# A sparse-coding kernel: the second search's only cell read out of a row on chip instead of gathered

## The chip, the cores and the metric

The kernel runs on one core of a Trainium2 chip. The metric is the device time of one execution in microseconds; the time before is a median of three runs. A core has five engines with a program each, which meet through semaphores: TensorE (PE, matrix multiplications), VectorE (DVE), ScalarE (ACT), GpSimd (POOL) and SyncE (SP). Here GpSimd issues the indirect DMAs (gathers) and the adds to the output, and SyncE the plain loads and stores.

## The reference

Two residual layers over a batch of 16 images of 64 channels, 128 x 128. `_gn` is a group normalisation with 32 groups.

```python
x = x + circular_conv3x3(_gn(x), L0_conv_weight)
x = x + L1(_gn(x), L1_conv_dictionary)

# L1: each patch of 4 x 4 x 64 channels (1024 numbers) is coded by 5 of 512 normalised atoms
D = dictionary / norm(dictionary);  X = patches;  G = D.T @ D + 1e-5 * eye
h = h_bar = (D.T @ X).T
for k in range(1, 6):
    index = argmax(abs(h * ~mask));  mask[index] = True
    if k > 1:
        G_stack = G[I, index]                    # the cells: new atom against earlier ones
        w = solve_triangular(L, G_stack)         # one more row of the Cholesky factor
        L = [[L, 0], [w, sqrt(clip(1 - sum(w * w), 1e-5))]]
    I = I + [index]
    x_stack = solve(L.T, solve(L, h_bar[I]))
    h = h_bar - x_stack @ G[I]                   # the rows: the chosen atoms against all 512
coeffs[I] = x_stack;  out = D @ coeffs           # put back into the image
```

## The kernel before

An image has 1024 patches: eight tiles of 128, one patch to a partition, in two groups of four tiles. A group is searched five times. One search (`search`, on VectorE) takes the maximum of each tile's 512 scores (L1105), finds its place (L1114), writes the atom's number (`which`, L1117) and sign, and from it the addresses of its cells in the Gram matrix (`cell`, L1123). A cell is the product of the new atom with one chosen before, so the search k (counted from 0) has k cells in each tile and 4k in a group. In HBM lie the Gram matrix twice: as single cells (`gram_rows`) and as rows of 512 with a large negative number on the diagonal (`marked_rows`).

GpSimd waits for the addresses, gathers the cells one by one into `v` (`find_cells`, L778), then the new atom's row for each of the four tiles into `u` (`find_rows`, L794). VectorE computes from the cells a further row of a triangular factor (`factor_row`, L1153 to L1185: `nl`, the squares, the pivot, its reciprocal `rd`, the amplitude `na`), makes the rows that arrived orthogonal to the kept ones (`project`, L1245) and subtracts them from the correlation h (L1254). ScalarE makes scores out of h (L969), and the next search can begin. After the fifth search `coefficients` solves backwards for the five numbers `xc`.

Two groups are interleaved on every engine so that one can wait while the other computes. A period of the program is ten searches, `UNITS = ((1,0,0),(2,1,3),(1,0,1),(2,1,4),(1,0,2),(1,1,0),(1,0,3),(1,1,1),(1,0,4),(1,1,2))`, with (images back, group, search k). A longer head (18 searches) and tail (32) stand around eleven such periods. All other work is placed into this frame by hand-written tables: `VECTOR_PLAN` names, for each of 16 slots a search, the steps of algebra ("al"), the additions into coefficient planes ("ce": a test for equality, L1002, and a multiply-add, L1010), the additions of an atom ("pk", L1023: the fourth tile of a group is reconstructed out of five atoms' rows, scaled by the coefficients) and the parts of the normalisation ("gn", L1037 to L1070, whose last copies `shift`). `ADD_PLAN` places GpSimd's fetches of atoms ("get", L817) and adds to the output ("add", L802, which waits until ScalarE has evicted the reconstruction), `SCALAR_PLAN` ScalarE's work, and TensorE's order is written out in `head`, `period` and `tail`: convolutions, correlations with the atoms, transposes of the planes ("turn"), reconstructions ("recon"), the two averages of the statistics (L1372) and the bias (L1377).

In the last image, cells of one group's searches are read otherwise: `read_cells` compares a row of the numbers 0 to 511 (`count`) with the new atom's number, multiplies by a kept row and sums, on VectorE (L1141). Each such operation gives one cell of 128 patches.

## Time and profile before

| | |
|---|---|
| median of three runs | 3295.68 us (3295.4 to 3302.02) |
| the profiled execution | 3296.47 us, span 3294.3 us |
| TensorE's mean granted clock | 0.934 of full speed |
| VectorE, GpSimd and TensorE busy | 79%, 63%, 87% |
| ten middle periods | from 700 to 2588.99 us, 188.9 us each |

In the lists of instructions below, a time in brackets is idle time of the engine just before the instruction, with what ended it. "issue" is time in which it waited for nothing that the profile shows.

### The profile page before, as it was taken

To read this page: it belongs to the slowest core of one execution; us is meant where nothing else is said; L and a number is where in the kernel's file an instruction comes from. 1 tells how busy PE (TensorE), PEld (TensorE's weight loads), DVE (VectorE), ACT (ScalarE), POOL (GpSimd) and SP (SyncE) were. 2 spreads that over 40 slices of the span, in tenths; PEclk is the share of its full clock that TensorE was granted. 3 is DMA by queue.
4 is the path that set the end of the run, shared out by engine and by line. 5 is a ranking of instruction groups with operands and counts; after the bars stand their busy time and mean duration, and the time that the engine had idled before them with its cause. 6 is when DMAs were issued, how large, how long until landed. Compare 5 with 4: busy or idle time off the path is not lost.

```text
span 3294.3 us, 34009 instructions
## 1 busy us (share of the span) xinstructions
PE 2872.8 (87%) x9552; PEld 1315.8 (40%) x9552; DVE 2594.3 (79%) x6666; ACT 1786.3 (54%) x2995; POOL 2091.0 (63%) x2005
## 2 busy tenths in 40 slices
PE   4998879899989899989999989999999998986456
PEld 1343334344434344444434444444434434443233
DVE  1246887887888788888978888888878988888884
ACT  4456554746556465646646564655646564454232
POOL 0035666667767776676766676776776667767752
PEclk9998989999999999999999999999999999998778
DMA  4434535545556454654656454555645463544344
GB/s 148 143 101 169 200 121 177 160 142 172 157 182 199 160 159 134 198 169 152 184 172 183 142 183 144 174 158 186 199 156 156 141 192 113 155 143 109 99 119 96
DMA packets 161948, 514.31 MB, mean 156 GB/s; under 512 B 58464, under 2 KB 58720, under 8 KB 144736
## 3 DMA queue, kind: packets, MB, share of 16 engines
q0 software_dynamic: 114048, 288.08, 32.1%
q1 hardware_dynamic: 47712, 224.06, 19.0%
q8 instruction: 77, 1.26, 0.2%
q14 instruction: 111, 0.91, 0.1%
HBM read 373.58 MB, written 138.41 MB: 155 GB/s over the span
## 4 chain that ended last, share of the span: by engine, by line
POOL 37%; DVE 22%; issue 15%; PE 12%; DMA 9%; ACT 3%; POOLq 0%; ACTq 0%; DVEq 0%
POOL v L778 31%; DVE u L1245 7%; DVE idx L1114 5%; DMA u<-marked_rows,which 4%; PE gen_ps L1321 4%; POOL u L794 4%; DVE top L1105 4%; DMA atom<-atom_rows,which 3%; PE conv_ps L1391 3%; DVE h L1254 3%; DMA v<-gram_rows,cell 2%; PE gen_ps L1335 2%; POOL atom L817 1%; PE conv_ps L1398 1%; PE gen_ps L1352 1%
## 5 line engine op out<-in xcount | busy, mean ns | idle before, releaser
L778 POOL DMA_INDIRECT v<-gram_rows,cell x1256 | 1336.0, 1064 | 688.6 <-issue 360.6
L1335 PE MATMUL gen_ps<-dn,z 128*128 128x512 f32 x2048 | 926.1, 611 | 62.5 <-ACT z L900 59.6
L969 ACT ACTIVATE score<-h 128x512 f32<-128x512 f32 x640 | 384.3, 605 | 928.8 <-DVE h L1254 589.5
L1321 PE MATMUL gen_ps<-ct,dt 128*128 128x384 f32 x2048 | 766.7, 524 | 69.0 <-ACT rb L888 29.1
L1391 PE MATMUL conv_ps<-xh,wc 128*128 128x512 f32 x1536 | 731.8, 628 | 90.2 <-ACT xa L922 74.1
L794 POOL DMA_INDIRECT u<-marked_rows,which x504 | 509.0, 1010 | 188.3 <-issue 152.9
L1335 PEld LDWEIGHTS gen_ps<-dn,z 128*128 128x128 f32 x2048 | 395.3, 196 | 568.4 <-issue 495.5
L1245 DVE SCALAR_TENSOR_TENSOR u<-u,nl 128x512 f32<-128x512 f32 x748 | 515.4, 746 | 75.0 <-DMA u<-marked_rows,which 73.6
L1321 PEld LDWEIGHTS gen_ps<-ct,dt 128*128 128x128 f32 x2048 | 397.5, 205 | 383.7 <-issue 162.6
L1105 DVE MAX8 top<-score 128x8 f32<-128x512 f32 x640 | 420.5, 688 | 109.9 <-ACT score L969 99.5
L1391 PEld LDWEIGHTS conv_ps<-xh,wc 128*128 128x128 f32 x1536 | 300.3, 201 | 466.0 <-issue 464.9
L1114 DVE FIND_INDEX8 idx<-h 128x8 uint32<-128x520 f32 x640 | 434.2, 692 | 0.0
L1254 DVE SCALAR_TENSOR_TENSOR h<-u,na,h 128x512 f32<-128x512 f32 x504 | 353.8, 744 | 8.9 <-DMA u<-marked_rows,which 8.6
L1400 PE MATMUL conv_ps<-xh,wq 64*64 64x512 f32 x1536 | 359.3, 597 | 0.0
L1398 PE MATMUL conv_ps<-xh,wq 64*64 64x512 f32 x1536 | 359.2, 597 | 0.0
L900 ACT ACTIVATE z<-xa,fac 128x512 f32<-128x512 f32 x256 | 293.0, 1254 | 58.1 <-PE gen_ps L1335 49.9
L888 ACT ACTIVATE rb<-gen_ps 128x512 f32<-128x512 f32 x256 | 268.8, 1105 | 89.9 <-PE gen_ps L1323 72.0
L1010 DVE SCALAR_TENSOR_TENSOR ce<-hot,xc,ce 128x512 f32<-128x512 f16 x384 | 276.6, 746 | 13.5 <-ACT ce L869 6.7
L922 ACT ACTIVATE xa<-conv_ps,shift 128x1024 f32<-128x1024 f32 x128 | 141.6, 1106 | 185.4 <-PE conv_ps L1400 185.3
L817 POOL DMA_INDIRECT atom<-atom_rows,which x160 | 168.3, 1052 | 57.9 <-issue 46.9
L1398 PEld LDWEIGHTS conv_ps<-xh,wq 64*64 64x64 f32 x1536 | 102.0, 131 | 238.5 <-issue 238.5
L1023 DVE SCALAR_TENSOR_TENSOR atom<-atom,xc 128x1024 f32<-128x1024 f32 x128 | 163.4, 1276 | 28.0 <-DMA atom<-atom_rows,which 23.0
(122 smaller groups left out, 2056.6 us busy)
## 6 DMA issues: line engine op xcount, KB each, us to landing
xh<-x_paired SPq DMA_DIRECT2D x128, 650.0 KB, 4.9
y_rows<-xa SPq DMA_DIRECT2D x64, 1024.0 KB, 9.1
y_rows<-rb POOLq DMA_DIRECT2D x64, 1024.0 KB
xs<-x_pairs SPq DMA_DIRECT2D x120, 512.0 KB
v<-gram_rows,cell POOLq DMA_INDIRECT x1256
u<-marked_rows,which POOLq DMA_INDIRECT x504, 4.2
xa<-x_pairs SPq DMA_DIRECT2D x4, 1024.0 KB, 8.0
atom<-atom_rows,which POOLq DMA_INDIRECT x160, 8.8
```

Of the source, the lines that this page charges most:

```text
L778: pool.indirect_dma_start(v[:, g, k - 1, j, t:t + 1], None, cells, bass.IndirectOffsetOnAxis(ap=cell[:, g, k // (KMAX - 1), j, t:t + 1], a ...
L794: pool.indirect_dma_start(kept(img, g, k, t), None, marked, bass.IndirectOffsetOnAxis(ap=which[:, img % CO_RING, g, k, t:t + 1], axis=0))\
L969: act.activation(score[t % 2][:], h[:, g * T + t, 0:ATOMS], ACT.Abs).then_inc(score_ready[g], 1)
L1105: dve.max(top8[:, t, :], score[t % 2][:]).then_inc(top_found[g], 1)
L1114: dve.max_index(idx8[:, t, :], h[:, g * T + t, ATOMS:HW], h[:, g * T + t, :]).then_inc(located[g], 1)
L1245: dve.scalar_tensor_tensor(kept(img, g, k, t), kept(img, g, j, t), nl[:, g, k - 1, j, t:t + 1], kept(img, g, k, t), ALU.mult, ALU.add).the ...
L1254: dve.scalar_tensor_tensor(hh, kept(img, g, k, t), na[:, img % 2, g, k, t:t + 1], hh, ALU.mult, ALU.add)\
L1321: pe.matmul(to[:, 0:TURNED * P], dt_[:, a, d, :], ct[:, g % CT_RING, a, :], start=(a == 0), stop=(a == NA - 1))
L1335: last = pe.matmul(to[:], z[:, t % 2, d // PATCH, d % PATCH, :], dn[:, d, :], start=(d == 0), stop=(d == ND - 1))
L1391: pe.matmul(conv_ps[:, a], wc[:, tap, a * CIN:a * CIN + P], rows[:, a + 1:a + 2 * CP:2, tap:tap + W], start=(tap == 0), stop=False)
L1398: pe.matmul(conv_ps[above, a], wq[second, tap, :], rows[second, a:a + 2 * CP - 1:2, tap:tap + W], start=False, stop=(tap == TAPS - 1))
L1400: last = pe.matmul(conv_ps[below, a], wq[first, tap, :], rows[first, a + 2:a + 2 * CP + 1:2, tap:tap + W], start=False, stop=(tap == TAPS ...
```

## The change

In the second search of each group (k = 1) there is one cell in each tile: the product of the second atom with the first. The first atom's row lies on chip in `u`, since nothing has been projected out of it. The change reads this cell out of that row on VectorE, with the comparison that the last image uses already. The addresses of the cell are not written, its four gathers are not issued, and GpSimd's gathers of the rows wait for `which` itself. Four reads become four more steps of the second search's algebra (nine, before five); they write what they don't need into one buffer, `junk`, and each waits for the one before. The places of all steps in the tables for VectorE, ScalarE and GpSimd, TensorE's order and the use of its result banks are new. The sequence of searches is as it was.

```diff
+READ = {1: 1}
+GATHERED = [k - READ.get(k, 0) for k in range(KMAX)]
+CELLS = T * sum(GATHERED[:KMAX - 1])
+CELL_STEPS = [k for k in range(1, KMAX) if GATHERED[k] > 0]
...
 VECTOR_PLAN = {
-    63: [(1, ("al", 0, 1, 3)), (2, ("ce", 0, 0, 0)), (1, ("al", 0, 1, 1))],
+    62: [(1, ("al", 0, 1, 7))],
...
 ADD_PLAN = {
-    0: [(3, ("get", 1, 3)), (3, ("get", 1, 4))], 1.5: [(2, ("get", 0, 0)), (2, ("get", 0, 1)), (2, ("get", 0, 2))],
-    2.5: [(3, ("add", 0, 1))], 5.5: [(3, ("add", 1, 0)), (2, ("get", 0, 3)), (2, ("get", 0, 4))],
-    6.5: [(3, ("add", 1, 1))], 7: [(2, ("get", 1, 0))],
-    7.5: [(2, ("get", 1, 1)), (2, ("get", 1, 2)), (2, ("add", 0, 0))],
+    -1: [(3, ("get", 1, 3))], 0.5: [(3, ("add", 0, 0)), (3, ("get", 1, 4))], 2: [(3, ("add", 0, 1))],
+    2.5: [(2, ("get", 0, 0)), (2, ("get", 0, 1)), (2, ("get", 0, 2))], 5: [(2, ("get", 0, 3))],
+    5.5: [(2, ("get", 0, 4)), (3, ("add", 1, 0))], 6.5: [(2, ("get", 1, 0))],
+    7: [(2, ("get", 1, 1)), (2, ("get", 1, 2)), (3, ("add", 1, 1))],
 }
...
             def find_rows(img, g, k):
-                if k == 0:
-                    pool.wait_ge(which_ready[g], at(img, KMAX, 1))
+                if k not in CELL_STEPS:
+                    pool.wait_ge(which_ready[g], at(img, KMAX, k + 1))
...
                 for n, (back, g, k) in enumerate(order):
-                    if k > 0:
+                    if k in CELL_STEPS:
                         find_cells(i - back, g, k)
...
             def read_cells(img, g, k):
...
+                    if k == 1:
+                        for t in range(T):
+                            dve.wait_ge(row_loaded[g][t], at(img, 16 * (KMAX - 1), 16))
                     for t in range(T):
+                        m = (img * GROUPS + g) * T + t
+                        if m:
+                            dve.wait_ge(cell_read, m)
+                        dve.scalar_tensor_tensor(junk[:], count[:], which[:, img % CO_RING, g, k, t:t + 1],
+                                                 kept(img, g, k - 1, t), ALU.is_equal, ALU.mult,
+                                                 accum_out=v[:, g, k - 1, k - 1, t:t + 1]).then_inc(cell_read, 1)
                         yield
...
             def period(i):
...
                 average(i, 1)
-                recon(i - 3, 1, 6)
+                average(i + 1, 0)
                 recon(i - 3, 1, 7)
-                average(i + 1, 0)
-                turn(i - 2, 0, 1)
+                bias(i + 1, (i + 1) % 2)
+                correlate(i, 0)
                 turn(i - 2, 0, 2)
+                correlate(i, 1)
                 recon(i - 2, 0, 0)
+                convolve(i + 1, 0)
                 recon(i - 2, 0, 1)
-                bias(i + 1, (i + 1) % 2)
-                convolve(i + 1, 0)
                 recon(i - 2, 0, 2)
                 recon(i - 2, 0, 3)
-                correlate(i, 0)
-                correlate(i, 1)
                 correlate(i, 2)
+                correlate(i, 3)
```

On GpSimd, in a middle period, from the cells of group 1's fourth search to those of its fifth (`cell_found0` and `cell_found1` tell that a group's addresses are written, `which_ready0` that its atoms are). Before:

```order
L778 DMA v<-gram_rows,cell 128x1 [waits cell_found1]
L778 DMA v<-gram_rows,cell 128x1 x11
L794 DMA u<-marked_rows,which 128x512 x4
L817 DMA atom<-atom_rows,which 128x1024 [waits recon_done,which_ready0]
L817 DMA atom<-atom_rows,which 128x1024 [waits atom_step,which_ready0] x2
L778 DMA v<-gram_rows,cell 128x1 [waits cell_found0]
L778 DMA v<-gram_rows,cell 128x1 x3
L794 DMA u<-marked_rows,which 128x512 x4
L802 DMA y_rows<-rb 128x2048 [waits x1_out1,recon_out]
L778 DMA v<-gram_rows,cell 128x1 [waits cell_found1]
L778 DMA v<-gram_rows,cell 128x1 x15
```

And of the change:

```order
L799 DMA v<-gram_rows,cell 128x1 [waits cell_found1]
L799 DMA v<-gram_rows,cell 128x1 x11
L815 DMA u<-marked_rows,which 128x512 x4
L823 DMA y_rows<-rb 128x2048 [waits x1_out1,recon_out]
L815 DMA u<-marked_rows,which 128x512 [waits which_ready0]
L815 DMA u<-marked_rows,which 128x512 x3
L838 DMA atom<-atom_rows,which 128x1024 [waits recon_done,which_ready0]
L838 DMA atom<-atom_rows,which 128x1024 [waits atom_step,which_ready0] x2
L799 DMA v<-gram_rows,cell 128x1 [waits cell_found1]
L799 DMA v<-gram_rows,cell 128x1 x15
```

The four gathers of group 0's second search are gone from between the atom fetches and the 16 gathers; its rows wait for the atoms, and the add to the output stands ahead of these rows, the fetches behind them.

On VectorE, around the fifth search of group 1, whose cells are written by the row that ends in 128x16; `v_loaded0` tells that the cells of group 0 have landed. Before:

```order
L1254 SCALAR_TENSOR_TENSOR h<-u,na,h 128x512 [waits row_step1] x2
L1105 MAX top<-score 128x8 [waits score_ready1] x2
L1162 SCALAR_TENSOR_TENSOR nl<-v,rd 128x4 [waits alg_step0,v_loaded0,signed0]
L1105 MAX top<-score 128x8 [waits score_ready1] x2
L1109 TENSOR_TENSOR h<-top,plus_minus 128x4x8 [waits top_found1]
L1114 MAX_INDEX idx<-h 128x8 [waits aimed1] x4
L1117 TENSOR_TENSOR which<-idx 128x4 [waits located1]
L1119 TENSOR_TENSOR pos<-idx 128x4
L1123 SCALAR_TENSOR_TENSOR cell<-which 128x16 [waits which_ready1]
L1128 SCALAR_TENSOR_TENSOR hsel<-pos,h 128x4 [waits signed1]
```

And of the change:

```order
L1126 MAX top<-score 128x8 [waits score_ready1] x4
L1130 TENSOR_TENSOR h<-top,plus_minus 128x4x8 [waits top_found1]
L1135 MAX_INDEX idx<-h 128x8 [waits aimed1] x4
L1138 TENSOR_TENSOR which<-idx 128x4 [waits located1]
L1140 TENSOR_TENSOR pos<-idx 128x4
L1145 SCALAR_TENSOR_TENSOR cell<-which 128x16 [waits which_ready1]
L1179 SCALAR_TENSOR_TENSOR junk,v<-count,which,u 128x512 [waits cell_read] x3
L1200 SCALAR_TENSOR_TENSOR nl<-v,rd 128x4 [waits alg_step0,cell_read]
L1205 TENSOR_TENSOR ss<-nl,v 128x4 [waits alg_step0]
L1215 TENSOR_SCALAR dd<-ss 128x4 [waits alg_step0]
```

The first row of the second search's algebra (`nl`) stood between the maxima and waited for gathered cells. Now three reads follow the handoff of 16 cells, and `nl` follows them; the first of the four reads stands further ahead, before the projection of group 1.

On VectorE, at the fourth search of group 0, whose cells are the 128x12; `atom_loaded2` and `atom_loaded3` tell that an atom's row has landed. Before:

```order
L1254 SCALAR_TENSOR_TENSOR h<-u,na,h 128x512 [waits signed1,row_loaded1_0]
L1254 SCALAR_TENSOR_TENSOR h<-u,na,h 128x512 [waits signed1,row_loaded1_1]
L1162 SCALAR_TENSOR_TENSOR nl<-v,rd 128x16 [waits solve_step]
L1254 SCALAR_TENSOR_TENSOR h<-u,na,h 128x512 [waits signed1,row_loaded1_2]
L1254 SCALAR_TENSOR_TENSOR h<-u,na,h 128x512 [waits signed1,row_loaded1_3]
L1167 TENSOR_TENSOR sq_last<-nl,v 128x16 [waits solve_step]
L1172 TENSOR_REDUCE ss_last<-sq_last 128x4 [waits solve_step]
L1023 SCALAR_TENSOR_TENSOR atom<-atom,xc 128x1024 [waits atom_step,atom_loaded2]
L1177 TENSOR_SCALAR dd_last<-ss_last 128x4 [waits solve_step]
L1002 TENSOR_SCALAR hot<-count,which 128x512 [waits plane_step]
L1010 SCALAR_TENSOR_TENSOR ce<-hot,xc,ce 128x512 [waits plane_step,first_plane]
L1023 SCALAR_TENSOR_TENSOR atom<-atom,xc 128x1024 [waits atom_step,atom_loaded3]
```

And of the change:

```order
L1126 MAX top<-score 128x8 [waits score_ready0] x2
L1044 SCALAR_TENSOR_TENSOR atom<-atom,xc 128x1024 [waits atom_step,atom_loaded2]
L1126 MAX top<-score 128x8 [waits score_ready0] x2
L1215 TENSOR_SCALAR dd_last<-ss_last 128x4 [waits solve_step]
L1130 TENSOR_TENSOR h<-top,plus_minus 128x4x8 [waits top_found0]
L1135 MAX_INDEX idx<-h 128x8 [waits aimed0] x4
L1219 RECIPROCAL rd<-dd_last 128x4 [waits solve_step]
L1138 TENSOR_TENSOR which<-idx 128x4 [waits located0]
L1140 TENSOR_TENSOR pos<-idx 128x4
L1145 SCALAR_TENSOR_TENSOR cell<-which 128x12 [waits which_ready0]
L1150 SCALAR_TENSOR_TENSOR hsel<-pos,h 128x4 [waits signed0]
L1291 SCALAR_TENSOR_TENSOR h<-u,na,h 128x512 [waits signed1,row_loaded1_0]
```

The addition of one atom stands now between the maxima ahead of the 12 cells; before, both stood behind them, ahead of the maxima of group 1. The second is still behind.

## Rows read from the trace of the kernel before

**Rows 1.** Page, part 1: busy time, share of the span and instructions
```profile
PE 2872.8 (87%) x9552; PEld 1315.8 (40%) x9552; DVE 2594.3 (79%) x6666; ACT 1786.3 (54%) x2995; POOL 2091.0 (63%) x2005
```

**Rows 2.** Page, part 4: the chain that ended last, by engine and by line
```profile
POOL 37%; DVE 22%; issue 15%; PE 12%; DMA 9%; ACT 3%; POOLq 0%; ACTq 0%; DVEq 0%
POOL v L778 31%; DVE u L1245 7%; DVE idx L1114 5%; DMA u<-marked_rows,which 4%; PE gen_ps L1321 4%; POOL u L794 4%; DVE top L1105 4%; DMA atom<-atom_rows,which 3%; PE conv_ps L1391 3%; DVE h L1254 3%; DMA v<-gram_rows,cell 2%; PE gen_ps L1335 2%; POOL atom L817 1%; PE conv_ps L1398 1%; PE gen_ps L1352 1%
```

**Rows 3.** Windows, four legs: length, busy of five engines, PE clock, DMA share, GB/s
```profile
1677.35:1719.84 42.49, 38.92 (x146) 16.34 (x146) 33.73 (x83) 23.68 (x35) 30.05 (x28) 0.95 0.68 219
1719.84:1770.66 50.82, 50.82 (x180) 22.46 (x180) 43.86 (x110) 37.65 (x70) 36.43 (x35) 0.97 0.48 133
1770.66:1814.30 43.64, 37.67 (x128) 19.86 (x127) 37.01 (x108) 23.02 (x43) 29.30 (x29) 0.88 0.71 224
1814.30:1867.28 52.98, 49.67 (x153) 22.60 (x155) 44.57 (x118) 26.30 (x40) 35.41 (x34) 0.97 0.38 112
```

**Rows 4.** Timeline, VectorE's cell instructions: start, duration, engine, line, operation
```profile
1719.84 0.17 DVE L1123 SCALAR_TENSOR_TENSOR cell<-which 128x16 uint32<-128x16 uint32 x1
1738.09 0.15 DVE L1123 SCALAR_TENSOR_TENSOR cell<-which 128x8 uint32<-128x8 uint32 x1
...
1814.30 0.17 DVE L1123 SCALAR_TENSOR_TENSOR cell<-which 128x16 uint32<-128x16 uint32 x1
1833.21 0.15 DVE L1123 SCALAR_TENSOR_TENSOR cell<-which 128x8 uint32<-128x8 uint32 x1
```

**Rows 5.** Timeline, GpSimd in the same period; in brackets its idle time before
```profile
1720.29 1.05 POOL L778 DMA_INDIRECT v<-gram_rows,cell  x1 [4.51 <-DVE cell L1123]
...
1741.88 0.94 POOL L778 DMA_INDIRECT v<-gram_rows,cell  x1 [0.30 <-issue]
...
1787.19 0.95 POOL L794 DMA_INDIRECT u<-marked_rows,which  x1 [0.30 <-issue]
...
1834.34 2.90 POOL L778 DMA_INDIRECT v<-gram_rows,cell  x1 [0.30 <-issue]
```

**Rows 6.** Page, part 5, the gathers: busy us, mean ns, idle before
```profile
L778 POOL DMA_INDIRECT v<-gram_rows,cell x1256 | 1336.0, 1064 | 688.6 <-issue 360.6
```

**Rows 7.** Timeline, VectorE's stalls and atom additions
```profile
212.73 0.16 DVE L1162 SCALAR_TENSOR_TENSOR nl<-v,rd 128x4 f32<-128x4 f32 x1 [6.75 <-DMA v<-gram_rows,cell]
...
1715.20 0.16 DVE L1162 SCALAR_TENSOR_TENSOR nl<-v,rd 128x4 f32<-128x4 f32 x1 [1.30 <-issue]
...
1775.93 1.28 DVE L1023 SCALAR_TENSOR_TENSOR atom<-atom,xc 128x1024 f32<-128x1024 f32 x1 [1.99 <-DMA atom<-atom_rows,which]
...
1779.50 1.34 DVE L1023 SCALAR_TENSOR_TENSOR atom<-atom,xc 128x1024 f32<-128x1024 f32 x1 [1.10 <-DMA atom<-atom_rows,which]
...
1797.52 0.16 DVE L1070 COPY shift<-conv_ps 128x1 f32<-128x1 f32 x1 [2.59 <-PE conv_ps L1377]
```

**Rows 8.** The last image's reads, L1141: count, ns minimum/median/maximum, first and last start
```profile
L1141 DVE SCALAR_TENSOR_TENSOR junk_sums<-count,which,u x12: 737/742/751, 3157.5 to 3221.5; 128x512 bf16<-128x512 f16 x12
L1141 DVE DVE_READ_ACCUMULATOR junk_sums<-count,which,u x12: 74/78/82, 3158.2 to 3222.1; 128x1 f32 x12
```

**Rows 9.** Timeline, VectorE: one pair of plane work ahead of the cells at 1738.09
```profile
1736.03 0.81 DVE L1002 TENSOR_SCALAR hot<-count,which 128x512 f16<-128x512 f16 x2
1736.77 1.40 DVE L1010 SCALAR_TENSOR_TENSOR ce<-hot,xc,ce 128x512 f32<-128x512 f16 x2
```

**Rows 10.** Page, part 6, the row gathers: last number is us from issue to landing
```profile
u<-marked_rows,which POOLq DMA_INDIRECT x504, 4.2
```

**Rows 11.** Windows, gathers of cells alone: length, GpSimd busy, PE clock, DMA, GB/s
```profile
1650.80:1663.30 12.50, 4.72 (x5) 1.00 0.42 147
1720.20:1726.50 6.30, 5.00 (x5) 0.81 0.34 68
```

**Rows 12.** Timeline, TensorE's two averages
```profile
1775.39 0.39 PE L1372 MATMUL conv_ps<-mv,avg 128*128 128x5 f32 x2 [0.80 <-ACT mv L692]
...
1784.22 0.59 PE L1372 MATMUL conv_ps<-mv,avg 128*128 128x5 f32 x2 [2.96 <-DVE fac L1046]
```

More of the change, by code:

```diff
@@ L65 @@
 ROWS = T * sum(range(KMAX - 1))
-CELLS = T * sum(range(KMAX - 1))
-FORWARD = [max(0, 2 * (k - 1)) for k in range(KMAX)]
+READ = {1: 1}
+GATHERED = [k - READ.get(k, 0) for k in range(KMAX)]
+CELLS = T * sum(GATHERED[:KMAX - 1])
+FORWARD = [max(0, 2 * (m - 1)) for m in GATHERED]
+CELL_STEPS = [k for k in range(1, KMAX) if GATHERED[k] > 0]
 FACTOR = [0, 5] + [6] * (KMAX - 2)
@@ L692, in statistics, with last_pursuit, gathered @@
                 act.activation(mv[:, n, 2:5], avg[:, P:], ACT.Copy, scale=mv[:, n, 0:1]).then_inc(gn_ready[n], 1)
-        def read_in_place(img, g, k):
+        def last_pursuit(img, g, k):
             return img == images - 1 and g == GROUPS - 1 and k > 1
+        def gathered(img, g, k):
+            return 1 if last_pursuit(img, g, k) else GATHERED[k]
         def cells_by(img, g, k):
-            return sum(T if read_in_place(img, g, n) else T * n for n in range(1, k + 1))
+            return sum(T * gathered(img, g, n) for n in range(1, k + 1))
         def steps_of(img, g, k):
-            return FACTOR[k] if read_in_place(img, g, k) else ALG_OF[k]
+            return FACTOR[k] if last_pursuit(img, g, k) else ALG_OF[k]
         def steps_by(img, g, k):
@@ L773, in find_cells @@
             def find_cells(img, g, k):
-                pool.wait_ge(cell_found[g], at(img, KMAX - 1, k))
+                pool.wait_ge(cell_found[g], at(img, len(CELL_STEPS), CELL_STEPS.index(k) + 1))
                 for t in range(T):
-                    for j in range(1 if read_in_place(img, g, k) else k):
+                    for j in range(gathered(img, g, k)):
                         pool.indirect_dma_start(
@@ L1631, in tail @@
                 recon(i - 2, 1, 1)
-                turn(i - 1, 0, 0)
                 recon(i - 2, 1, 2)
```

236 lines of the change are left out of this document (124 added, 112 removed), and 496 rows, old and new, of tables (BANKS, HEAD_SCALAR_PLAN, HEAD_VECTOR_PLAN, SCALAR_PLAN).

## The prediction

> **What bounds the kernel now.** I read the totals first [rows 1]: TensorE is busy for 87% of the span, VectorE for 79%, GpSimd for 63%. By shares alone TensorE would be the bound. The chain of waits says otherwise [rows 2]: only 12% of it is TensorE, while 37% is GpSimd, 22% VectorE and 15% "issue", the 0.30 us between two GpSimd DMA instructions. GpSimd's one-element gathers on L778 alone are 31%. So the loop "VectorE finds the atoms, GpSimd gathers cells and rows, they land, VectorE projects" sets the pace, and each group's five searches pass through it in turn.
>
> The reader can cut one steady period of an image at the instructions that write the cells, since GpSimd starts a run of gathers on each. That gives four legs [rows 3]: (b) 42.49 us, from the 12 cells of group 1's fourth search to the 16 of its fifth; (c) 50.82, to group 0's fourth; (d) 43.64, to group 0's fifth; (e) 52.98, to group 1's fourth. The sum is 189.93 us; I take this period for all eleven of the middle.
>
> Legs (c) and (e) belong to GpSimd. In (c) the cells of group 0's third search are written 18.25 us after the handoff (1738.09 against 1719.84 [rows 4]), but GpSimd comes to the first of these eight gathers only at 1741.88 [rows 5], 22.04 us after it, each gather following the one before by 0.30 us of issue. In (e) the same cells stand ready after 18.9 us (1833.21 against 1814.30), while the sixteenth gather starts at 1834.34, lasts 2.90 and frees GpSimd at 1837.24, after 22.9 us. Before the run of 16, GpSimd was idle for 4.51 us (at 1720.29): it waits for VectorE there. So legs (b) and (d) belong to VectorE and what it waits for.
>
> **What the change removes.** 128 of 1256 gathers, eight a period, at 1064 ns and 0.30 of issue each [rows 6]: 128 x 1.364 = 175 us of GpSimd's time, 10.9 a period. I cost this at almost nothing, because these four gathers run in (b) and (d), ahead of a run of 16 that starts only when VectorE has finished the next search; the 4.51 us of idling there grow instead. What was late for VectorE goes too: in (b) the multiplication on L1162 stalled 1.30 us for a cell [rows 7], and in the first image, where nothing else was there to do, 6.75 us at 212.73.
>
> **What it adds.** 128 reads on VectorE. The same operation stands in the last image: 742 ns, and 78 ns to read the accumulator [rows 8]. Each waits for the one before, so 0.82 us each, 6.6 us a period, if the wait leaves no gap; with a gap as long as two accumulator reads it would be 0.98, my upper bound. A read cannot cost less than nothing, and where it lies beside GpSimd's run it costs nothing. Queued behind the waiting read are the rest of the factor row, then the projection of the second search; the other group's search stands ahead of three (group 0) or two (group 1) of the reads.
>
> **Leg by leg.**
>
> (b): the stall of 1.30 goes, one read of 0.82 comes in just ahead of group 1's fourth projection, where its rows had been awaited. -0.5; bounds -1.3 (the read hidden) and +0.8 (the stall goes for nothing).
>
> (c): three reads, 2.5 us, now follow the handoff of 16. But the three pairs of plane work that had stood ahead of the third search's cells move behind them; a pair with its tests costs 2.06 us (1736.03 to 1738.09 [rows 9]). 18.25 + 2.5 - 6.2 = 14.6 us, against 22.04 for GpSimd: all hidden, with 7 us of cover. If that cover were gone, every microsecond would count. On the far side one addition of an atom (L1023, 1.28 us [rows 7]) is now between the maxima of group 0's fourth search, ahead of the handoff: +1.3; bounds 0 (it fills a wait for a score) and +3.3 (its row is as late as the 1.99 us that it waited before).
>
> (d): VectorE waited 1.99 and 1.10 us for atom rows, and 2.59 us for TensorE's bias before it copied the shift at 1797.52, just ahead of group 0's projection [rows 7], 26.9 us after the handoff. The first wait leaves the leg, and TensorE now reaches the bias after one reconstruction, not after two transposes and two reconstructions: the last wait should go. What is late next are the rows: GpSimd issues the first at 1787.19 [rows 5], 16.5 us after the handoff; two issues of 1.25 and a landing of 4.2 us [rows 10] give 23.2. That is -3.7; one read now stands between the maxima that follow, +0.8. Together -2.9; bounds -4.5 (the read hidden, and the landing counted from the start of the second issue) and 0 (the other wait for an atom, or the projection itself, takes it back).
>
> (e): two reads (1.6 us) and one addition more (1.3) stand ahead of the third search's cells, one pair of planes less (2.1): 18.9 + 0.8 = 19.7 us against GpSimd's 22.9. Hidden, with 3.2 us of cover: 0; bounds 0 and +2, if the reads take 1.0 us and both additions wait.
>
> Sum of a period: -0.5 + 1.3 - 2.9 + 0 = -2.1 us, times eleven -23. Ten second searches lie in the head and the tail: the first gains 6.75 less four reads of 0.82, the other nine 0.5 each: -8. Against the profiled execution's own 3296.47 us (a span of 3294.3 and 2.2 around it) that is 3265.5; the median of the runs is 0.8 lower, so the forecast is **3265 us**. GpSimd's order changes as well: two adds to the output now stand ahead of the second search's rows, and one atom fetch is earlier. They cost nothing while GpSimd idles before a run of 16, as 4.51 us show; without that, 0.95 us and the 0.30 of issue each.
>
> **One rule weighed.** Of contention the rows show this: five gathers in a stretch where VectorE runs operations on two tensors take 5.00 us, in another stretch 4.72 [rows 11], 0.06 us more each. The Trainium skill, "SBUF — State Buffer", section "Who interferes with whom", says that a VectorE operation with two SBUF inputs and a GpSimd operation that reads SBUF exclude each other for a whole instruction, the later one being blocked. By that rule, a read could stop a gather for its length, which speaks against this change; the trace agrees at most in the 0.06 us. It is rival E below.
>
> **Rivals.**
>
> B, nothing moves. The gain of (d) is given back because its other waits only shift: (b) -0.5 and (c) +1.3 make +0.8 a period, eleven times +9, with -8 at the ends 3297, less 0.8: 3296. For it: legs (c) and (e) make 104 of 190 us, and the change removes nothing from their runs of 16 + 8 gathers and 4 rows. Against it: 5.7 us of waits in (d) are real.
>
> C, TensorE stops at the averages and sets the pace: slower. Now both averages stand side by side. The second waited 2.96 us for VectorE's factor (L1046) at 1784.22, although two reconstructions lay between it and the first at 1775.39 [rows 12]. If TensorE still comes to the first at that time, it would stand from 1775.8 to 1784.2, 8.4 us instead of 2.96. That is 5.4 us more idle in a period. TensorE is busy for 50.82 of 50.82 us in (c) and for 49.67 of 52.98 in (e) [rows 3]; in (d), where it pauses, the granted clock is 0.88 and not 0.97, a mean between its levels of 1.2 and 2.4 GHz. It decides once the work lost here runs over into (c), which has no idle time left to take it: then the 5.4 count in full, and less the 2.1 of gains that is +3.3 a period, +36, less 8 at the ends: 3324 us. Against it: two more reconstructions now precede the averages, so that it arrives some 5.5 us later (the two between them took 1784.22 - 2.96 - 1775.39 - 0.39), and VectorE has one atom addition less ahead of the factor.
>
> D, GpSimd's load counts. If the 175 us weigh as L778's busy time does, of which the chain holds 31% of 3294.3, or 1021 of 1336 us, then 133 us go: 3163. For it: the chain's share. Against it: GpSimd's idling ahead of the runs of 16.
>
> E, reads block gathers. Five reads a period lie beside runs of 16; 5 x 0.742 = 3.7, times eleven 41 on top of the forecast: 3306. Against it: 0.06 us a gather.
>
> That the gathers don't go is excluded: the second search has no cell instruction any more.
>
> **How the numbers follow.** Chances: forecast 0.50, B 0.21, C 0.15, D 0.08, E 0.06. From no change a measurement tells about 0.2%, here 6.6 us: 3289 to 3302. The forecast's own range goes from half way to the legs' low bounds (-4.0 a period) to (c)'s upper bound alone (-0.1): 3243 to 3286. B falls within 0.2% for 0.15 and to either side for 0.03; C and E are slower; the forecast is faster for 0.46, no change for 0.03, slower for 0.01. Faster 0.46 + 0.08 + 0.03 = 0.57, same 0.18, slower 0.01 + 0.03 + 0.15 + 0.06 = 0.25. The range, 3205 to 3315, holds the forecast, B and E, and leaves out most of C and D.
>
> **What would show it.** Right: about 1128 gathers; (c) and (e) still 51 to 53 us, with the third search's cells ready before GpSimd's run of 16 ends; (d) near 41 us, its copy of the shift without a wait, and the projection waiting for rows; no stall at the second search's L1162. Wrong: the cells of a third search written after GpSimd came free; a wait of more than 4 us at TensorE's averages; gathers of 1.3 us beside reads; idling before the run of 16 gone; or (c) and (e) shorter by more than 2 us, which would mean that something other than their gathers held them.

## The result, and the profile after

The change takes 3245.96 us (median of three runs, 3243.49 to 3255.61) against 3295.68: a ratio of 0.985, with an interval of 0.9814 to 0.9886. It is faster by 50 us, where 31 had been forecast; beside the later experiments the kernel before had medians of 3288.67 to 3295.66, so a few of the 50 may be spread between runs. The profiled executions took 3243.49 us (span 3241.4) and 3296.47 (span 3294.3).

Page of the change, totals (part 1), the chain by engine and its largest line (part 4), the gathers (part 5) and the landing of a row (part 6):

```profile
PE 2826.2 (87%) x9552; PEld 1299.5 (40%) x9552; DVE 2697.6 (83%) x6890; ACT 1784.3 (55%) x2995; POOL 1989.4 (61%) x1877
...
POOL 32%; DVE 31%; issue 13%; PE 12%; DMA 9%; ACT 2%; DVEq 0%; POOLq 0%; ACTq 0%
...
L799 POOL DMA_INDIRECT v<-gram_rows,cell x1128 | 1182.8, 1049 | 651.5 <-DVE cell L1145 327.9
...
u<-marked_rows,which POOLq DMA_INDIRECT x504, 4.5
```

Beside [rows 1, 2, 6] this says: 128 gathers are gone, and GpSimd's busy time fell by 102 us. VectorE's rose by 103 us. GpSimd's share of the chain fell from 37% to 32%, VectorE's rose from 22% to 31%. By the totals alone work was merely exchanged.

Windows of the change, the legs (b), (c), (d), (e) of one middle period, with the columns of [rows 3]:

```profile
1637.63:1675.43 37.80, 37.61 (x126) 16.90 (x130) 34.77 (x82) 26.73 (x40) 24.91 (x24) 0.94 0.63 200
1675.43:1728.78 53.35, 53.35 (x200) 23.88 (x193) 47.91 (x122) 34.16 (x64) 35.78 (x35) 1.00 0.53 177
1728.78:1766.65 37.87, 33.39 (x92) 17.14 (x91) 36.52 (x102) 22.01 (x42) 29.61 (x24) 0.91 0.71 199
1766.65:1819.61 52.96, 47.24 (x179) 21.29 (x177) 47.14 (x126) 27.71 (x44) 37.44 (x35) 0.97 0.46 142
```

The time came out of (b) and (d). In (d) VectorE is busy for 36.52 of 37.87 us, before for 37.01 of 43.64: what went there is idling, not work. One period can mislead, though: (d) of [rows 3] was 2 us longer than the mean of its kind. Means over all eleven middle periods, from the starts of the cell instructions of each leg (us, as in all tables below; R is the ratio of times to the kernel before, run beside it):

| | (b) | (c) | (d) | (e) | period | first period starts | from last to end of span |
|---|---|---|---|---|---|---|---|
| before | 42.77 | 51.04 | 41.62 | 53.65 | 189.08 | 542.64 | 671.78 |
| after | 38.91 | 53.27 | 38.36 | 53.67 | 184.21 | 535.67 | 679.43 |
| difference | -3.86 | +2.23 | -3.26 | 0.02 | -4.87 | -6.97 | +7.65 |
| forecast | -0.5 | +1.3 | -2.9 | 0 | -2.1 | -8 at both ends together | |

Eleven times -4.87 is -53.6 us, and the two ends give +0.7: together the 52.9 us by which the spans differ. The columns of the ends rest on these instructions, the first of them of before, the others of after (VectorE, timeline):

```profile
535.67 0.17 DVE L1145 SCALAR_TENSOR_TENSOR cell<-which 128x12 uint32<-128x12 uint32 x1
...
2561.97 0.16 DVE L1145 SCALAR_TENSOR_TENSOR cell<-which 128x12 uint32<-128x12 uint32 x1
```
```profile
542.64 0.17 DVE L1123 SCALAR_TENSOR_TENSOR cell<-which 128x12 uint32<-128x12 uint32 x1
...
2622.52 0.17 DVE L1123 SCALAR_TENSOR_TENSOR cell<-which 128x12 uint32<-128x12 uint32 x1
```

In (b) two stalls of VectorE became short. Its timeline before, in the (b) of [rows 3], and then of the change:

```profile
1697.84 0.17 DVE L1153 TENSOR_TENSOR tmp<-nl,v 128x8 f32<-128x8 f32 x1 [4.15 <-DMA v<-gram_rows,cell]
...
1707.96 0.75 DVE L1245 SCALAR_TENSOR_TENSOR u<-u,nl 128x512 f32<-128x512 f32 x1 [1.26 <-DMA u<-marked_rows,which]
```
```profile
1655.50 0.17 DVE L1191 TENSOR_TENSOR tmp<-nl,v 128x8 f32<-128x8 f32 x1 [1.64 <-DMA v<-gram_rows,cell]
...
1658.77 4.13 DVE L1282 SCALAR_TENSOR_TENSOR u<-u,nl 128x512 f32<-128x512 f32 x6 [0.51 <-DMA u<-marked_rows,which]
```

The first is a wait for the fourth search's own 12 cells, the second for its rows. Neither has to do with the second search. In the means, group 1's projection starts 21.45 us after the handoff and not 23.61; GpSimd's run of 12 accounts for 1.18 of it (it ends 16.39 us after the handoff, before 17.57), and the landing of its last cells for 1.1 (VectorE takes its first step with them 1.82 us after the run's end, before 2.91). From the projection to the next handoff it is 17.46 us and not 19.16; VectorE's idling in there fell from 2.49 to 0.76.

### The profile page after: what moved, and what is told of

The parts are those of the page before. It is cut to its first block, busy times and chain, and to the rows that moved or that the text cites. A ratio compares the mean times of both kernels' runs of the same rounds, so it can differ in the third digit from the quotient of the medians.

```text
span 3241.4 us, 34201 instructions
## 1 busy us (share of the span) xinstructions
PE 2826.2 (87%) x9552; PEld 1299.5 (40%) x9552; DVE 2697.6 (83%) x6890; ACT 1784.3 (55%) x2995; POOL 1989.4 (61%) x1877
## 3 DMA queue, kind: packets, MB, share of 16 engines
q8 instruction: 77, 1.26, 0.2%
## 4 chain that ended last, share of the span: by engine, by line
POOL 32%; DVE 31%; issue 13%; PE 12%; DMA 9%; ACT 2%; DVEq 0%; POOLq 0%; ACTq 0%
POOL v L799 31%; DVE u L1282 10%; DVE idx L1135 6%; DMA u<-marked_rows,which 5%; DVE h L1291 4%; DVE top L1126 4%; PE conv_ps L1428 4%; PE gen_ps L1372 4%; DMA v<-gram_rows,cell 3%; PE conv_ps L1435 2%; PE gen_ps L1358 2%; POOL u L815 1%; PE gen_ps L1389 1%; DVE atom L1044 1%; DVE junk L1179 1%
## 5 line engine op out<-in xcount | busy, mean ns | idle before, releaser
L799 POOL DMA_INDIRECT v<-gram_rows,cell x1128 | 1182.8, 1049 | 651.5 <-DVE cell L1145 327.9
L1372 PE MATMUL gen_ps<-dn,z 128*128 128x512 f32 x2048 | 910.1, 601 | 44.0 <-ACT z L921 31.9
L1428 PE MATMUL conv_ps<-xh,wc 128*128 128x512 f32 x1536 | 718.3, 618 | 107.3 <-ACT xa L943 105.2
L1358 PE MATMUL gen_ps<-ct,dt 128*128 128x384 f32 x2048 | 758.8, 519 | 59.6 <-ACT rb L909 46.2
L815 POOL DMA_INDIRECT u<-marked_rows,which x504 | 552.5, 1096 | 208.7 <-issue 151.9
L1372 PEld LDWEIGHTS gen_ps<-dn,z 128*128 128x128 f32 x2048 | 387.3, 192 | 524.3 <-issue 479.3
L1126 DVE MAX8 top<-score 128x8 f32<-128x512 f32 x640 | 421.2, 688 | 77.2 <-ACT score L990 67.2
L1135 DVE FIND_INDEX8 idx<-h 128x8 uint32<-128x520 f32 x640 | 434.9, 693 | 0.1
L838 POOL DMA_INDIRECT atom<-atom_rows,which x160 | 176.5, 1103 | 89.4 <-issue 47.1
```

Source lines behind the costliest of these rows:

```text
L799: pool.indirect_dma_start(v[:, g, k - 1, j, t:t + 1], None, cells, bass.IndirectOffsetOnAxis(ap=cell[:, g, k // (KMAX - 1), j, t:t + 1], a ...
L815: pool.indirect_dma_start(kept(img, g, k, t), None, marked, bass.IndirectOffsetOnAxis(ap=which[:, img % CO_RING, g, k, t:t + 1], axis=0))\
L1126: dve.max(top8[:, t, :], score[t % 2][:]).then_inc(top_found[g], 1)
L1135: dve.max_index(idx8[:, t, :], h[:, g * T + t, ATOMS:HW], h[:, g * T + t, :]).then_inc(located[g], 1)
L1358: pe.matmul(to[:, 0:TURNED * P], dt_[:, a, d, :], ct[:, g % CT_RING, a, :], start=(a == 0), stop=(a == NA - 1))
L1372: last = pe.matmul(to[:], z[:, t % 2, d // PATCH, d % PATCH, :], dn[:, d, :], start=(d == 0), stop=(d == ND - 1))
```

## The experiments

In the edits, a table's key is a place in the program's frame, and an entry (n, ("al", g, k, m)) stands for m steps of the algebra of group g's search k, in the image n back. The first two runs take the change apart: reads in the old order, and the new order without reads.

**The reads alone.** The kernel before, with the change's functions, and with the four reads put where the rest of the second search's algebra stands:

```diff
-    52: [(1, ("al", 0, 1, 1))], 63: [(1, ("al", 0, 1, 3)), (2, ("ce", 0, 0, 0)), (1, ("al", 0, 1, 1))],
+    63: [(1, ("al", 0, 1, 8)), (2, ("ce", 0, 0, 0)), (1, ("al", 0, 1, 1))],
```

> The kernel before with all its own orders (VectorE, ScalarE, GpSimd, TensorE, banks), and only the second search's cells read instead of gathered; the four reads stand together with the rest of that factor row, behind the other group's handoff of 16 cells. If the orders made the gain, only the stall of 1.30 us in leg (b) goes and the reads lie beside GpSimd's runs (in (c) 18.3 + 3.3 = 21.6 us against 21.9, in (e) 18.9 + 3.3 = 22.2 against 23.3): about -1.3 a period, -14, and -7 at the start, so some 3275 us, faster by 0.5 to 0.8%. If taking the gathers away made the gain, most of the 50 us are here already: 3250 to 3260. If the reads come out from behind the runs of gathers, legs (c) and (e) are each 1 us or more longer and the time is 3296 or above.

Measured: R 1.0064 (1.0041 to 1.0086), slower. Legs 42.55, 51.53, 41.05, 53.36: the period is 0.6 shorter, the head 4.5 and the tail 11 longer. Taking 128 gathers away buys nothing in the old order with the reads in this place. It is not the place that they have in the change: all four stand behind the handoff here, the third search's cells are ready 22.1 and 22.8 us after it in (c) and (e), and GpSimd comes free after 22.1 and 22.6, so the cover is used up. A better place for them in the old order was not tried.

**The orders alone.** The change with its tables, where READ is empty: the second search's cells are gathered again.

```diff
-READ = {1: 1}
+READ = {}
```

> The changed kernel with all its new orders, but the second search's cells gathered again as before (one more run of four gathers on GpSimd, no reads). If the orders made the gain: leg (b) near 38 us since GpSimd idles 7.5 us ahead of the 16 gathers and four cost 5.2; leg (d) one or two us longer than the 38.4 of the change, since GpSimd idles only 2.7 us there; (c) and (e) as in the change: 184 to 186 us a period, 3240 to 3260 us in all. If taking the gathers away made the gain, the time goes back to 3285 to 3300 us.

Measured: R 0.9857 (0.9807 to 0.9908). Legs 38.31, 55.06, 37.43, 53.29, a period of 184.09: the whole gain, without a read. GpSimd's timeline, at the run of 16 of (c), whose cells VectorE wrote at 1679.22:

```profile
1680.84 0.94 POOL L966 DMA_INDIRECT atom<-atom_rows,which  x1 [0.31 <-issue]
1682.08 0.95 POOL L927 DMA_INDIRECT v<-gram_rows,cell  x1 [0.30 <-issue]
```

Here GpSimd doesn't idle before the run of 16, as it did in [rows 5]; it starts 2.9 us after the handoff, where 0.45 is usual (1.75 us late in the mean). So the four gathers cost (c) 1.8 us against the change, while the reads cost (b), (d) and (e) 0.6, 0.9 and 0.4. The two balance.

**Price of a read, and of neither.** Each read done twice; and neither reads nor gathers:

```diff
+            for again in range(2):
                 # one read, as in the change
```
```diff
-                # the four reads
+                dve.tensor_scalar(v[:, g, 0, 0, :], na[:, img % 2, g, 0, :], 0.0, None, ALU.mult).then_inc(cell_read, 1)
```

> The changed kernel with every read done twice (256 instead of 128). If reads cost only where they stand ahead of a handoff: (b) +0.8, (d) +1.6, (c) and (e) 0 (cover 7 and 2.7 us): +2.5 a period, +27, and some 10 to 15 at the ends: 3283 to 3290 us. If VectorE sets the pace throughout, all count: 6.6 a period, +72, and 33 at the ends: about 3350 us. If they are hidden everywhere: 3246 us.

> The changed kernel with the reads left out and nothing in their place but one small instruction that writes zeros as cells: the second search's cells are neither read nor gathered, so the factor rows are computed from zeros. It prices the reads. If they cost what stands ahead of handoffs (0.6 in (b), 0.9 in (d), 0.4 in (e)): 182.3 us a period, -21 us and a few at the ends on the change, ratio to before 0.977 to 0.980. If they are hidden: 0.985.

Measured: twice, R 1.0104 (1.0059 to 1.0149); neither, R 0.982 (0.9783 to 0.9858). Eight more reads a period made (c) 2.1 and (d) 2.9 us longer and the ends 32: some 80 us. All reads of the doubled kernel (count, ns minimum/median/maximum):

```profile
L1323 DVE SCALAR_TENSOR_TENSOR junk<-count,which,u x256: 721/752/818, 202.0 to 3160.4; 128x512 f16<-128x512 f16 x128
```

128 more of these at 0.75 and 0.08 us are 106 us: three quarters of that came through. (b) and (e) hid theirs. Leaving all work out gave some 10 us by R, which its interval doesn't tell from the change, and nothing in the profiled execution (a span of 3245.1 against 3241.4). One reason stands in ScalarE's timeline of the kernel with neither:

```profile
1854.11 1.06 ACT L784 ACTIVATE xs<-xs 128x1024 f32<-128x1024 f32 x1 [8.15 <-DMA xs<-x_pairs]
```

ScalarE works in order, and this chunk of an image stands ahead of the scores of a fifth search in (b). In 4 of 11 periods it isn't loaded yet, and (b) is 42 to 43 us there. In the change this happens in 1 of 11 (6.76 us at 2036.59). A faster searching loop is then held by a load that SyncE issued at its own time.

**Single moves.** Which of the moves gives the gain? The engines' tables can't be exchanged one by one, since their orders wait for each other, so single moves were made in the kernel before: the first step of the second search's algebra goes behind the handoff of 16; the bias goes ahead of two reconstructions; three atom fetches go behind the rows; all three.

```diff
-    52: [(1, ("al", 0, 1, 1))], 63: [(1, ("al", 0, 1, 3)), ...
+    63: [(1, ("al", 0, 1, 4)), ...
```
```diff
+                bias(i + 1, (i + 1) % 2)
                 recon(i - 2, 0, 0)
                 recon(i - 2, 0, 1)
-                bias(i + 1, (i + 1) % 2)
```
```diff
-    1.5: [(2, ("get", 0, 0)), (2, ("get", 0, 1)), (2, ("get", 0, 2))], 2.5: [(3, ("add", 0, 1))],
+    2.5: [(3, ("add", 0, 1)), (2, ("get", 0, 0)), (2, ("get", 0, 1)), (2, ("get", 0, 2))],
```

> The kernel before; one edit in VectorE's table of the middle periods: the first step of group 0's second factor row (the one that stalled 1.30 us for gathered cells between the maxima of group 1's fifth search) stands with the others behind the handoff of 16 cells, as in the change. If this stall is what leg (b) lost: (b) 42.8 to 41.5, 1.3 a period, -14 us, ratio 0.996. If the maxima wait for scores anyway: no change in (b), ratio 1.000.

> The kernel before; one edit in TensorE's middle period: the bias stands ahead of two reconstructions instead of behind them. If the wait of 2.6 us for the shift held the projection in leg (d): its start after the handoff goes from 25.0 to some 23, (d) from 41.6 to 39.5, -2 a period, -22 us, ratio 0.993. If rows or algebra are as late, (d) stays within 0.5 us and the ratio is 1.000. If TensorE, waiting for VectorE's factor at the bias, loses more than it gives, (e) or (c) grows by what (d) gains.

> The kernel before; one edit in GpSimd's table of the middle periods: the three atom fetches that were issued right behind the rows of group 1's fourth search are issued behind those of group 0's second search. If the rows of (b) were late because the fetches followed them on the queue: in (b) the second pair's wait of 1.3 us goes and the projection starts 1 us sooner, (b) -1 to -2.3, ratio 0.992 to 0.996. If the landing does not depend on what follows: only the second search's gathers and rows come 3.9 us sooner, the stall of 1.3 us goes, (b) -1.3, and the projection starts as before, 23.6 us after the handoff.

> The kernel before with these three moves together (row behind the handoff, bias earlier, fetches later). If they are what the new orders gained: (b) 42.8 to 39 or 40, (d) 41.6 to 39.5, together -4 to -5 a period, ratio 0.984 to 0.988, near the change's 0.985, with all gathers still there. If the gain is in the many other moves (atom additions, planes, scores): less than half of it, ratio above 0.993.

| | (b) | (c) | (d) | (e) | R (95%) |
|---|---|---|---|---|---|
| before | 42.77 | 51.04 | 41.62 | 53.65 | |
| algebra behind the handoff | 41.93 | 50.27 | 41.13 | 53.60 | 0.9972 (0.9949 to 0.9994) |
| bias earlier | 43.17 | 51.14 | 39.69 | 53.81 | 0.9971 (0.9952 to 0.9989) |
| fetches later | 42.03 | 50.92 | 41.10 | 53.44 | 0.9958 (0.994 to 0.9977) |
| all three | 42.29 | 50.18 | 40.18 | 54.89 | 0.992 (0.9893 to 0.9947) |

The bias is what was argued. VectorE's copy of the shift, with the bias moved and nothing else (the 12 cells were written at 1762.24):

```profile
1784.67 0.16 DVE L1070 COPY shift<-conv_ps 128x1 f32<-128x1 f32 x1
1784.79 4.07 DVE L1245 SCALAR_TENSOR_TENSOR u<-u,nl 128x512 f32<-128x512 f32 x6
```

The 2.59 us of [rows 7] are gone and the projection follows at once; in the mean it starts 23.04 us after the handoff, before 24.99. Together the three moves give about half of the change's gain; (e) becomes longer, as GpSimd now comes 1.0 us late for its run of 16. Yet (b) hardly moves: what made it shorter is something else.

**SyncE's stores.** The (b) of [rows 3] has 219 GB/s, its opposite in the change 200, and the stalls there are for cells and rows that land. SyncE stores half an image in two transfers of 1 MB. Where it does so before, and in the change (SyncE, timeline):

```profile
1699.17 0.82 SPq L753 DMA_DIRECT2D y_rows<-xa  x2
```
```profile
1667.77 0.83 SPq L774 DMA_DIRECT2D y_rows<-xa  x2
```

That is 21.8 us after the handoff, as the fourth search's rows are on their way, and 30.1 us after it in the change, when they have landed. The next run moves this alone, in the kernel before: the two stores wait for the 16 cells.

```diff
+                        if g == 0 and HEAD_IMAGES <= i < images - TAIL_IMAGES:
+                            sp.wait_ge(cell_found[1], at(i - 2, KMAX - 1, KMAX - 1))
```

> The kernel before; one edit in SyncE's program: in the middle periods the two stores of 1 MB of the image's first half, issued some 22 us into leg (b), wait until VectorE has written the 16 cells that end (b). If these stores hold up the cells and rows that land in (b): the run of 12 gathers is shorter or lands sooner, the projection starts 1 to 2 us earlier than 23.6 us after the handoff, its second half waits no more for rows: (b) 42.8 to 40 or 41, ratio 0.990 to 0.995. If GpSimd's own queue or VectorE sets it, (b) stays at 42.8 and the ratio at 1.000; if the stores only move their harm into (c), (c) grows by what (b) gains.

Measured: R 0.9926 (0.9902 to 0.9951). Legs 40.85, 50.98, 40.56, 53.76. In (b) the projection starts as late as before (23.75), but from there to the handoff it is 17.10 us (before 19.16, in the change 17.46), and VectorE's idling in it is 0.44 (2.49, 0.76). So the stores' place is worth about 2 us of (b) in the old order. In the change they come 28.7 to 35.7 us after the handoff in every period (before, 19.1 to 21.9), and most of the same stall is gone. (d) is 1.1 shorter without a reason that was looked for; single moves shift legs that they don't touch by up to 1 us, and less than that proves nothing here.

The other part of what (b) lost, 2.2 us up to the projection, came back with no single move: the run of 12 takes 17.6 us in all of them. The traces show two causes, though no run moves either alone. The first is a hold of gathers by VectorE. Two gathers of the run of 12 before, and the addition of an atom that the second meets (GpSimd, then VectorE):

```profile
1689.23 0.94 POOL L778 DMA_INDIRECT v<-gram_rows,cell  x1 [0.31 <-issue]
1690.48 1.94 POOL L778 DMA_INDIRECT v<-gram_rows,cell  x1 [0.30 <-issue]
```
```profile
1690.34 1.27 DVE L1023 SCALAR_TENSOR_TENSOR atom<-atom,xc 128x1024 f32<-128x1024 f32 x1
```

The addition ends at 1691.61, 1.13 us after the gather's start, and the gather takes 1.0 us longer than its neighbour. In the change 373 gathers of a cell start 0.1 us or more into a VectorE operation on two long tensors (reads, projections, subtractions, planes, atom additions) with at least 0.15 us of it left. All last 0.945 us and what is left of that operation less 0.13, within 0.12 us. (Before, 374 of 387 do; most others are the gather of 2.90 us in [rows 5] and its like, which stay unexplained.) 186 others start while VectorE searches a maximum or its place (L1126, L1135), which reads one tensor: they last 0.945 us in the median and 0.98 at most. In (b) the run of 12 lost 2.44 us to such holds before and loses 1.25 in the change, where the atom additions stand elsewhere: they held it for 1.43 us and hold it for 0.61.

The second is SyncE's loads of 512 KB. In (b), before and then in the change (SyncE, timeline):

```profile
1688.01 7.29 SPq L614 DMA_DIRECT2D xs<-x_pairs  x3
```
```profile
1654.24 4.64 SPq L631 DMA_DIRECT2D xs<-x_pairs  x2
```

Before, three are issued between 10.7 and 18 us after the handoff, around the end of the run of 12; in the change two, from 16.6 us on, when the run has ended. In three periods of the change the first comes at 15.7 to 16.1 us, before the end at 16.4, and VectorE's first step with the cells is 2.5 to 3.2 us after that end; in the other eight it comes at 16.5 or later, and the step is 1.4 to 1.5 us after.

**Towards a better version.** Three kernels start from the change. The first puts all reads where the fourth stood; the second reads group 0's cells only and gathers group 1's; the third is the second with ScalarE's waiting step moved later, from slot 11 to 19.

```diff
-    47: [(1, ("al", 0, 1, 1))], ...
+    62: [(1, ("al", 0, 1, 8))], ...
```
```diff
-READ = {1: 1}
+READ = ({1: 1}, {})
```
```diff
-    11: [..., (-1, ("st", 4)), (-1, ("st", 5)), (0, ("ev", 3))],   19: [(-1, ("st", 6))],
+    11: [..., (-1, ("st", 4)), (0, ("ev", 3))],   19: [(-1, ("st", 5)), (-1, ("st", 6))],
```

> The changed kernel with the reads that stand ahead of a handoff (one in leg (b), two in leg (d)) moved behind it, to the place of the fourth. If reads ahead of a handoff cost their length and those behind are hidden: (b) -0.8, (d) -0.8 to -1.6, (c) and (e) unchanged (cover of 7 us and of 2.7 us against 1.6 more of reads): -1.6 to -2.4 a period, 3220 to 3230 us. If the rows' landing sets the start of the projections in (b) and (d), only the read between the maxima gains: -0.7 a period, 3238 us. If the reads in (e) come out from behind the 16 gathers, (e) is longer by 1 us or more and nothing is gained.

> The changed kernel with reads for group 0 alone; group 1's second search gathers its cells as before. From the run with all gathers under the new orders, gathers cost 1.8 us in (c) (GpSimd comes late to the 16 gathers of group 1) and reads 0.9 in (d) and 0.4 in (e): so (b) 38.9, (c) 53.3, (d) 37.4, (e) 53.3, 182.9 against 184.2 a period, -14 us on the change, ratio to before about 0.981. If GpSimd, with four gathers more in (d), comes late to its run of 16 in (e), nothing is gained: 0.985.

> The run with reads in group 0 alone, and one edit more in ScalarE's table of the middle periods: the last of three sums over the next image's chunks that stand ahead of the scores of group 1's fifth search (it waits 2 to 9 us for a chunk's load) stands behind the scores of group 0's third search. In 3 of its 11 periods this wait made the scores late and leg (b) 43 us long instead of 38.6. If that was the wait which took the gain back: no period with (b) over 40 us, 3 x 4.5 = 13 us less, ratio to before about 0.980 (0.9837 without the edit). If ScalarE's sum only gets in the way at its new place, (c) grows by 2 us or more and the ratio stays at 0.984 or above.

| | (b) | (c) | (d) | (e) | median | R (95%) |
|---|---|---|---|---|---|---|
| after | 38.91 | 53.27 | 38.36 | 53.67 | 3245.96 | 0.985 (0.9814 to 0.9886) |
| reads later | 39.33 | 53.41 | 38.80 | 54.02 | 3270.41 | 0.9924 (0.9899 to 0.995) |
| group 0 only | 39.85 | 53.56 | 38.35 | 53.58 | 3238.56 | 0.9837 (0.982 to 0.9853) |
| and the step moved | 38.69 | 55.81 | 39.03 | 53.70 | 3266.08 | 0.9908 (0.9886 to 0.9931) |

None can be told from the change as better: "group 0 only" has the lowest median, but its interval lies within that of the change; the other two lie at or above its upper end. With the reads later nothing was gained in (b), where the projection waits for rows in nine of eleven periods, and the first period starts 10.6 us later; in (d) GpSimd became late for its run of 12 (by 0.65 us in the mean), whose cells were written at 1752.77:

```profile
1752.60 0.98 POOL L955 DMA_DIRECT2D y_rows<-rb  x1 [8.45 <-ACT rb L1041]
1753.88 1.37 POOL L931 DMA_INDIRECT v<-gram_rows,cell  x1 [0.30 <-issue]
```

GpSimd sat for 8.45 us on an add that waits for ScalarE's eviction, with the run of 12 behind it. In the change the same add leaves 1.2 us to spare here, 0.8 in the mean, and none in two of eleven periods:

```profile
1727.03 0.98 POOL L823 DMA_DIRECT2D y_rows<-rb  x1 [6.29 <-ACT rb L909]
1729.22 1.37 POOL L799 DMA_INDIRECT v<-gram_rows,cell  x1 [1.20 <-DVE cell L1145]
```

The moved step cured (b): 38.69, with no period of 42. But in (c), after the handoff at 1697.19, VectorE now waits longer for ScalarE's scaling of the atoms:

```profile
1720.86 2.67 DVE L1180 SCALAR_TENSOR_TENSOR atom<-atom,xc 128x1024 f32<-128x1024 f32 x2 [5.96 <-ACT atom L1034]
```

In the change that wait is there too, at 1.74 us. (b) gained 1.2 and (c) lost 2.3: what one leg won, the next gave back.

## Why the prediction was right or wrong

The direction and the mechanisms of (c) to (e) held. (b) was wrong in what it waits for: its further 3.4 us a period, 37 in all, are more than the 19 us between 31 and 50, and (c) and the ends took the rest back. Step by step.

**The removal** was costed at almost nothing, because GpSimd idles before the run of 16 that follows. That held as far as it was tried: the reads alone gave R 1.0064, the orders alone 0.9857. What the gathers filled was mostly idle time (in the new orders those of (b) make GpSimd 1.75 us late for (c)): GpSimd's idling before the run of 16 grew from 5.01 to 7.45 us in (c) and from 0.74 to 2.55 in (e).

**The reads** were taken at 0.82 us each. In (c) three stand in a row, and a gather lies beside each of the first two (VectorE, then GpSimd):

```profile
1675.53 0.74 DVE L1179 SCALAR_TENSOR_TENSOR junk<-count,which,u 128x512 f16<-128x512 f16 x1
...
1676.31 0.75 DVE L1179 SCALAR_TENSOR_TENSOR junk<-count,which,u 128x512 f16<-128x512 f16 x1
...
1677.11 0.75 DVE L1179 SCALAR_TENSOR_TENSOR junk<-count,which,u 128x512 f16<-128x512 f16 x1
```
```profile
1675.88 1.21 POOL L799 DMA_INDIRECT v<-gram_rows,cell  x1 [6.20 <-DVE cell L1145]
1677.39 1.29 POOL L799 DMA_INDIRECT v<-gram_rows,cell  x1 [0.30 <-issue]
1678.99 0.94 POOL L799 DMA_INDIRECT v<-gram_rows,cell  x1 [0.30 <-issue]
```

They start 0.78 and 0.80 us apart, a little under 0.82.

**(b), -0.5: the step that failed.** The wait that goes was taken to be the stall of 1.30 us for the second search's cell. (b) lost 3.86, far beyond the bound of -1.3, and loses it without any read (38.31 in the orders alone). What held VectorE were the fourth search's own cells (4.15 us of idling in the (b) that was read) and its rows. Both waits stood in the trace. The prediction looked for what the removed gathers had made late and left out what the moved orders would do to three things: the stores on SyncE's queue, worth about 2 us by their own run; VectorE's long operations, the atom additions above all, that hold up gathers, 1.2 us by the traces; and SyncE's loads beside the landing of cells, 1.1 us by the traces.

**(c), +1.3**: measured +2.23, within its bounds. The cover holds: the third search's cells are ready 15.10 us after the handoff (14.6 forecast), GpSimd comes free after 22.07. The projection to the handoff grew by 1.54, of which the addition between the maxima is 1.28 as said. What was not foreseen: VectorE's wait for ScalarE's scaling of the atom, in all 4.8 us before and 25.0 in the change, hidden in part, and rows that land 0.3 us later.

**(d), -2.9**: measured -3.26. The copy of the shift has no wait any more. VectorE's timeline in the change, whose 12 cells were written at 1728.78:

```profile
1747.05 0.14 DVE L1091 COPY shift<-conv_ps 128x1 f32<-128x1 f32 x1
...
1749.62 2.08 DVE L1282 SCALAR_TENSOR_TENSOR u<-u,nl 128x512 f32<-128x512 f32 x3
```

The projection's start gained 3.7 us in the means (24.99 to 21.28), as worked out; but its place is 2 us earlier than the 23.2 forecast, and there is no wait for rows ahead of it: the rows have landed by then, so two issues and a landing were too long a sum, and the period taken as the base was 2 us longer than the mean. The two errors cancel.

**(e), 0**: measured 0.02. The cells are ready after 20.37 us (19.7 forecast), GpSimd is free after 23.13.

**Head and tail, -8**: measured +0.7. The head gave 7.0, near the 6.75 us of its stall, but by luck. VectorE's cells of the third and the fourth search in the first image, before and then in the change:

```profile
229.51 0.17 DVE L1123 SCALAR_TENSOR_TENSOR cell<-which 128x8 uint32<-128x8 uint32 x1
...
259.68 0.17 DVE L1123 SCALAR_TENSOR_TENSOR cell<-which 128x12 uint32<-128x12 uint32 x1
```
```profile
219.82 0.17 DVE L1145 SCALAR_TENSOR_TENSOR cell<-which 128x8 uint32<-128x8 uint32 x1
...
241.48 0.70 DVE L1126 MAX8 top<-score 128x8 f32<-128x512 f32 x1 [4.72 <-ACT score L990]
...
259.68 0.17 DVE L1145 SCALAR_TENSOR_TENSOR cell<-which 128x12 uint32<-128x12 uint32 x1
```

The stall goes and the third search's cells are written 9.7 us sooner, but VectorE then waits for the other group's scores, and the fourth search's cells come at the same time as before. The 7.0 arise later in the head, where was not looked for; the five kernels whose edits lie in the middle periods alone, with the head of before, start their first period at 536.5 to 542.0 us, so it is little more than a spread between executions. The tail lost 7.7. The orders alone lose 7.2 there too, so it isn't the reads as such; the kernel with neither reads nor gathers loses 1.3, "group 0 only" 2.0. Why the second search's cells cost the tail so much in the new orders was not looked for.

**B, nothing moves**, fell with (d). **C, the averages**: the wait did grow. TensorE's matmuls of the averages waited for VectorE's factor, in all, us and times, before and then in the change:

```profile
  DVE fac L1046: 16.6, 8
```
```profile
  DVE fac L1067: 50.0, 13
```

In the middle periods of the change such a wait takes 3.2 to 3.6 us (5.0 and 9.1 in the head), under the 4 us that would have been C's sign, and TensorE is busy for 33.39 of 37.87 us in (d) and the leg got shorter, so the wait doesn't set its pace. Whether some of (c)'s further 0.9 us comes of it stays open.

**D, GpSimd's load counts**, fell with the reads alone: the chain's share of an engine says who stood on the path, not what is gained by taking work from it.

**E, reads block gathers**: they do, and the price is small. The two gathers beside reads took 1.21 and 1.29 us, the length that the prediction named as a sign of being wrong, the next one 0.94; of all gathers that lie beside a read for over 0.4 us, 36, the mean is 1.26 against a median of 0.95 for the rest. The Trainium skill, "SBUF — State Buffer", section "Who interferes with whom", gives the ports that the two engines share to whichever issues first, for its whole instruction, and has the other blocked. The trace agrees: the gather at 1677.39 starts 0.28 us into a read of 0.75, and of the 0.47 left 0.34 is added to it. So the prediction misread its rows when it found at most 0.06 us a gather: the five of [rows 11] met only the ends of operations, while a gather at 1690.48 in the same trace lost 1.0. Its price for E, a whole read of 0.742 for each of five, was too high too: reads hold gathers for 0.6 us a period in (c) and 0.3 in (e). The run of 16 in (c) ends 21.77 us after the handoff, before 21.65: it hardly counts.

The range of 3205 to 3315 held 3246; the likeliest case's own, 3243 to 3286, held it at its edge.

## What to carry to other kernels

When a change comes with new orders, run the orders without it and it without the orders first: here the edit that gives the change its name was worth nothing that the intervals tell (R 0.985 with it, 0.9857 without), and the orders all the rest. Price every wait of a leg that ends for a landing, not just those for what is removed, and look at the other queues for the transfers that land at the same time, and at VectorE for the operations that a gather meets. A cheaper step frees nothing in a leg whose pace an in-order wait behind it sets (an add, a load); the one such wait that was moved here lengthened the leg that follows.

## What the runs showed that was not expected

Two stores of 1 MB on SyncE's queue, issued while gathered rows are on their way, cost 2 us of waiting for those rows: moving nothing else gave R 0.9926. A gather that starts inside a VectorE operation on two long tensors lasts longer by what is left of that operation less 0.13 us, up to 1.0 us for an atom addition of 1.27. And in the new orders 128 gathers, 175 us of GpSimd's time with their issue, can't be told from the 106 us of reads that replaced them, though a second 106 us of reads cost some 80.
